# Second mixture's routing in tiles of 128 tokens in output order, batch by batch between the chunks of the attention

**Profiler page.** How to read it: one execution, slowest core, us unless ns; L and a number is a source line. 1 busy time by engine, 2 the same in 40 slices (tenths; PEclk the granted TensorE clock), 3 DMA queues, 4 the chain that set the end, 5 groups by cost and what they waited for, 6 DMA issues and landing times.

```text
span 825.9 us, 18791 instructions
## 1 busy us (share of the span) xinstructions
PE 624.2 (76%) x4430; PEld 532.9 (65%) x4431; DVE 460.5 (56%) x1652; ACT 440.0 (53%) x1585; POOL 387.1 (47%) x529
## 2 busy tenths in 40 slices
PE   3788850039999999346899984999967760899993
PEld 2567650039999999323445544999966760899993
DVE  4478753017777777599803453343446754355552
ACT  2456641028999999224633334577734440566662
POOL 4047777738888888666300000000003774366663
PEclk9755555559999999768999995899985555899998
DMA  6701112113333332344200116222121223333330
GB/s 238 219 31 54 52 57 77 54 52 94 94 90 90 90 90 81 115 156 134 68 22 19 49 51 214 75 74 68 49 102 46 100 103 123 105 107 106 98 97 9
DMA packets 64387, 73.38 MB, mean 89 GB/s; under 512 B 11605, under 2 KB 51289, under 8 KB 64085
## 3 DMA queue, kind: packets, MB, share of 16 engines
q1 hardware_dynamic: 53636, 49.53, 20.0%
q0 software_dynamic: 10704, 23.33, 8.3%
HBM read 40.14 MB, written 33.13 MB: 89 GB/s over the span
## 4 chain that ended last, share of the span: by engine, by line
PE 56%; POOL 14%; DVE 10%; issue 9%; ACT 4%; DMA 3%; SPq 1%; DVEq 0%; POOLq 0%; ACTq 0%
PE ps L1005 16%; POOL expert_slots L555 11%; PE ps L1021 10%; PE ps L1163 7%; PE ps L1145 4%; PE ps L933 2%; PE ps L1092 2%; PE ps L997 2%; PE ps L905 2%; PE ps L947 2%; DVE stat L1191 2%; PE ps L1094 1%; ACT catB L650 1%; PE ps L1126 1%; DVE X L1485 1%
## 5 line engine op out<-in xcount | busy, mean ns | idle before, releaser
L1005 PE MATMUL ps<-xT,uT 128*128 128x128 f32 x1288 | 174.1, 279 | 0.4
L1005 PEld LDWEIGHTS ps<-xT,uT 128*128 128x128 f32 x1288 | 159.6, 195 | 2.9 <-issue 2.6
L555 POOL DMA_INDIRECT expert_slots<-catB,pos x42 | 40.8, 972 | 230.9 <-DVE pos L1349 219.7
L581 POOL DMA_INDIRECT expert_results<-O,dest x105 | 109.3, 1041 | 29.8 <-issue 25.2
L997 PE MATMUL ps<-ident,XB 128*128 128x128 f32 x161 | 44.9, 279 | 70.0 <-DMA XB<-expert_slots 70.0
L1424 DVE SCALAR_TENSOR_TENSOR hid<-ps,uT,gate 128x128 f32<-128x128 f32 x210 | 63.9, 346 | 49.7 <-ACT gate L749 48.7
L555 POOL DMA_INDIRECT expert_slots<-travel,pos x63 | 60.9, 966 | 55.5 <-DVE pos L1349 36.9
L732 ACT ACTIVATE xT<-ps 128x128 f32<-128x128 f32 x161 | 45.5, 283 | 74.7 <-PE ps L997 63.6
L875 ACT ACTIVATE gram_dn<-ps 128x128 f32<-128x128 f32 x256 | 66.3, 323 | 35.4 <-PE ps L1149 35.4
L755 ACT ACTIVATE hid<-ps,uT 128x128 f32<-128x128 f32 x224 | 63.9, 368 | 33.6 <-PE ps L1005 33.6
L585 POOL DMA_INDIRECT out<-O,dest x56 | 56.1, 1001 | 42.2 <-POOL dest L566 25.5
(11 more groups left out here) (250 smaller groups left out, 1282.0 us busy)
## 6 DMA issues: line engine op xcount, KB each, us to landing
XB<-expert_slots SPq DMA_DIRECT2D x56, 130.0 KB
XB<-expert_slots SPq DMA_DIRECT2D x105, 66.0 KB
travel<-expert_results SPq DMA_DIRECT2D x14, 448.0 KB, 4.1
travel<-attention_x SPq DMA_DIRECT2D x32, 98.0 KB
travel<-attention_xf SPq DMA_DIRECT2D x32, 98.0 KB
gu_y<-in_wtab SPq DMA_DIRECT2D x1, 3088.0 KB, 16.7
X<-in_x SPq DMA_DIRECT2D x1, 2688.0 KB, 9.2
gu_y<-in_wtab SPq DMA_DIRECT2D x1, 2064.0 KB, 9.6
```

The source lines that it names most:

```text
L555: po.indirect_dma_start(out=slots[r], out_offset=bass.IndirectOffsetOnAxis(ap=pos[t][:, k, n:n + 1], axis=0), in_=TG[r][t][k][:, n, :], in ...
L581: po.indirect_dma_start(out=results, out_offset=bass.IndirectOffsetOnAxis(ap=dest[u][:, 0:1], axis=0), in_=O[u % OUT_SLOTS][:, :], in_offs ...
L1005: ins = mm(ps[2 + u % 4][:, c * BLK:(c + 1) * BLK], WB[u % W_SLOTS][:, c * P:(c + 1) * P], xT[u % 2][:, :], start=True, stop=True)
```

**Timings so far.**

| what | value |
|---|---|
| median of three runs | 827.96 us |
| the profiled execution | 827.63 us, its span 825.9 us |
| PE busy | 624.2 us (76%) |
| DVE busy | 460.5 us (56%) |
| ACT busy | 440.0 us (53%) |
| POOL busy | 387.1 us (47%) |
| chain that ended last | PE 56%, POOL 14%, DVE 10%, issue 9% |
| HBM traffic | read 40.14 MB, written 33.13 MB |

**Task.**

```python
def _attn(feat):
    a = feat / (jnp.linalg.norm(feat, axis=1, keepdims=True) + EPS_ATTN)
    a = jax.nn.relu(jnp.einsum('bcn,bdn->bcd', a, a))
    a = a / (jnp.sum(a, axis=1, keepdims=True) + EPS_ATTN)
    return a
...
a1 = _attn(xf)
x_5 = jnp.einsum('bcd,bdn->bcn', a1, xf).reshape(b, c, h, w)
a2 = _attn(x_0.reshape(b, c, h * w))
x_6 = jnp.einsum('bcd,bdn->bcn', a2, xf).reshape(b, c, h, w)
return _cbr(x_0 + x_5 + x_6, w6)
...
logits = xt @ Ws + bs
probs = jax.nn.softmax(logits, axis=-1)
prob_max = jnp.max(probs, axis=-1)
routes = jnp.argmax(probs, axis=-1)
...
out = jnp.einsum('te,etd->td', onehot, y)
out = out * prob_max[:, None]
...
x = x + _L0_conv_ref(_ln_c(x), L0_conv_labels, L0_conv_weight, L0_conv_bias)
t = _to_tokens(x)
t = t + _L0_ffn_ref(_ln_t(t), ...)
x = _from_tokens(t, x)
x = x + _L1_conv_ref(_ln_c(x), ...)
t = _to_tokens(x)
t = t + _L1_ffn_ref(_ln_t(t), ...)
x = _from_tokens(t, x)
```

**Change tried.** The sum of the attention is written to Z, which takes the place of X, in the order of the output: image by image, and the 49 pixels of one image side by side. A chunk of 8 images is then 392 adjacent columns, and three tiles of 128 tokens can be cut from what two neighbouring chunks have filled. Two chunks make a batch of 6 tiles (the eighth batch has 7). The routing of a batch is spread over four steps behind its chunks, and every engine's program is written out for 20 steps in all, 16 with a chunk. The residual can no longer be read from X, where a tile held other tokens: each group of X is stored to DRAM during the convolutions and read back for each batch, as rows of 128 tokens, into four places. The products of all chunks go to one PSUM bank, where two took turns before. The table for ScalarE's functions and the scaled weights w6 are loaded ahead of the attention.

```diff
 CHUNKS = B // CB
+BATCHES = CHUNKS // 2
...
 
...
@@ -168,7 +173,8 @@
         nrm = sb("nrm", [P, ROW])
         rnrm = [sb(f"rnrm{u}", [P, ROW]) for u in range(2)]
         H = sb("H", [P, ROW, C])
-        HT = sb("HT", [P, GW])
+        HT_A2 = sb("HT_A2", [P, ROW * RW1])
...
@@ -176,10 +182,7 @@
         at_gram = [gram_dn[:, :, :, :].rearrange("p u m c -> p (u m c)")[:, i * TGW:(i + 1) * TGW]
                    .rearrange("p (n c) -> p n c", c=RW) for i in range(4)]
 
-        TGW1 = ROW * RW1
-        at_cat = [catB_buf[:, i * TGW1:(i + 1) * TGW1].rearrange("p (n c) -> p n c", c=RW1) for i in range(3)]
-        at_cat.append(travel[:, 0:TGW1].rearrange("p (n c) -> p n c", c=RW1))
-        TG = [[at_travel[0:2], at_travel[2:4], at_gram[0:2], at_gram[2:4]], [[rows] for rows in at_cat]]
+        TG0 = [at_travel[0:2], at_travel[2:4], at_gram[0:2], at_gram[2:4]]
         YK = [[travel[:, (2 * u + k) * GW:(2 * u + k + 1) * GW] for k in range(2)] for u in range(2)]
...
 
-        XB = [sb(f"XB{u}", [P, RW1]) for u in range(UNR)]
+        XB_cols = sb("XB", [P, UNR * RW1])
+        XB = [XB_cols[:, u * RW1:(u + 1) * RW1] for u in range(UNR)]
+
+        row_homes = (pads_cols[:, 0:2 * HALF_TILES * RW1], XB_cols[:, 0:2 * HALF_TILES * RW1],
+                     travel[:, 4 * ATT_W:4 * ATT_W + 2 * HALF_TILES * RW1], HT_A2[:, :])
+        TG1 = [home.rearrange("p (n c) -> p n c", c=RW1) for home in row_homes]
...
@@ -335,20 +345,27 @@
         def sent(r, g):
 
             slot = g % ROW_SLOTS
-            before = sum(TOPK[r0] * len(range(slot, GROUPS, ROW_SLOTS)) for r0 in range(r))
-            return 16 * ROW * (before + TOPK[r] * (g // ROW_SLOTS + 1))
+            groups = len(range(slot, GROUPS, ROW_SLOTS)) if r == 1 else g // ROW_SLOTS + 1
+            own = sum(len(batch_tiles(k)) for k in range(slot, g + 1, ROW_SLOTS)) if r == 1 else 0
+            return 16 * (ROW * TOPK[0] * groups + own)
+
+        def half_tiles(k, h):
+
+            first = HALF_TILES * (2 * k + h)
+            return range(first, NPIX if (k, h) == (BATCHES - 1, 1) else first + HALF_TILES)
+
+        def batch_tiles(k):
+            return range(half_tiles(k, 0).start, half_tiles(k, 1).stop)
...
-
-            step(0, 0)
-            step(1, 1)
-            with eng.Fori(1, CHUNKS // 2) as i:
-                step(2 * i, 0)
-                step(2 * i + 1, 1)
+        def batch_at(step, lag):
+
+            return (step - lag) // 2 if step >= lag and (step - lag) % 2 == 0 and (step - lag) // 2 < BATCHES else None
+
+        STEPS = 2 * (BATCHES - 1) + 6
...
                 if g > 0:
                     store(a2_d, g - 1, (g - 1) % 2, c_a2, c_a2o)
...
+            def load_residual(k):
+
+                if k >= ROW_SLOTS:
+                    sp.wait_ge(s_scat[k % ROW_SLOTS], sent(1, k - ROW_SLOTS))
+                tiles = batch_tiles(k)
+                rows = tokens_d.rearrange("b (n c) -> (b n) c", c=C)[tiles.start * P:tiles.stop * P, :]
+                sp.dma_start(TG1[k % ROW_SLOTS][:, 0:len(tiles), AT_X:RW1],
+                             rows.rearrange("(t p) c -> p t c", p=P)).then_inc(s_resid[k % ROW_SLOTS], 16)
 
             for g in range(GROUPS):
...
-            with sp.Fori(1, CHUNKS // 2) as i:
-                load_att(2 * i, 0)
-                load_att(2 * i + 1, 1)
-
+            sp.wait_ge(s_saved, 16 * GROUPS)
+            for k in range(ROW_SLOTS):
+                load_residual(k)
+            for c in range(2, CHUNKS):
+                load_att(c)
+                if c % 2 == 0 and c // 2 - 1 >= ROW_SLOTS:
+                    load_residual(c // 2 - 1)
+            load_residual(BATCHES - 1)
 
             sp.wait_ge(a_app, CHUNKS)
...
+            def send_tiles():
+
+                for k in range(BATCHES):
+                    t = k % ROW_SLOTS
+                    po.wait_ge(R[1]["pos"], k + 1)
+                    po.wait_ge(R[1]["t"], k + 1)
+                    for n in range(len(batch_tiles(k))):
+                        po.indirect_dma_start(
+                            out=slots[1], out_offset=bass.IndirectOffsetOnAxis(ap=pos[t][:, 0, n:n + 1], axis=0),
+                            in_=TG1[t][:, n, :], in_offset=None).then_inc(s_scat[t], 16)
 
...
-            def relu_step(c, u):
-                for b in range(4):
-                    act.wait_ge(a_gram, 4 * c + b + 1)
-
-                    wait_from(act, a_app, c - 1)
-                    for m in range(4):
-                        k, i = divmod(m, 2)
-                        at = CB * k + image_of(b, i)
-                        ins = act.activation(gram[u][:, 4 * b + m, :], ps[b][:, m * P:(m + 1) * P], ACT.Relu,
-                                             accum_out=gsum[u][:, at:at + 1])
-                    ins.then_inc(a_relu, 1)
-
-            over_chunks(act, relu_step)
             act.wait_ge(s_wts2, 16 * 16)
             act.activation(perm[:, :], w6_s[:, :], ACT.Copy, scale=BN_SCALE).then_inc(d_w6, 1)
             act.preload_act_table_set("natural_log_exp_and_others")
-            route(1)
+            s1 = R[1]
+
+            def relu_bank(c, b):
+                u = c % 2
+                act.wait_ge(a_gram, 4 * c + b + 1)
+
+                wait_from(act, a_app, c - 1)
+                for m in range(4):
+                    k, i = divmod(m, 2)
+                    at = CB * k + image_of(b, i)
+                    ins = act.activation(gram[u][:, 4 * b + m, :], ps[b][:, m * P:(m + 1) * P], ACT.Relu,
+                                         accum_out=gsum[u][:, at:at + 1])
+                ins.then_inc(a_relu, 1)
+
+            def deviations_of(k):
+                act.wait_ge(s1["var2"], k + 1)
+                nt = len(batch_tiles(k))
+                act.activation(nrm[:, 0:nt], mv[1][:, 0:nt, 1], ACT.Ln, bias=eps_t[:, :]).then_inc(s1["ln"], 1)
+                act.wait_ge(s1["ln"], k + 1)
+                act.activation(sd[1][:, 0:nt], nrm[:, 0:nt], ACT.Exp, scale=-0.5).then_inc(s1["sd2"], 1)
+
+            def normalise_tokens(k):
+                rows = TG1[k % ROW_SLOTS]
+                act.wait_ge(s1["nm2"], k + 1)
+                scale_shift(1, lambda n: rows[:, n, AT_X:RW1], lambda n: rows[:, n, 0:C], len(batch_tiles(k))
+                            ).then_inc(s1["t"], 1)
+
+            def turned_tokens(k, h):
+                act.wait_ge(s1["ttr"], 2 * k + h + 1)
+
+                wait_from(act, s1["log"], k)
+                nt, at = len(half_tiles(k, h)), HALF_TILES * h
+                act.activation(H[:, at:at + nt, :].rearrange("p n c -> p (n c)"), ps[6][:, 0:nt * P],
+                               ACT.Copy).then_inc(s1["tt"], 1)
+
+            def exponents(k):
+                tiles = batch_tiles(k)
+                act.wait_ge(s1["best"], k + 1)
+                act.activation(wide[:, tiles.start:tiles.stop, :], wide[:, tiles.start:tiles.stop, :],
+                               ACT.Exp).then_inc(s1["exp"], 1)
+
+            def step(c):
+                new, ready, turned_k, chosen = (batch_at(c, lag) for lag in (2, 3, 4, 5))
+                if c < CHUNKS:
+                    relu_bank(c, 0)
+                if chosen is not None:
+                    exponents(chosen)
+                if turned_k is not None:
+                    turned_tokens(turned_k, 1)
+                if c < CHUNKS:
+                    relu_bank(c, 1)
+                if ready is not None:
+                    normalise_tokens(ready)
+                if c < CHUNKS:
+                    relu_bank(c, 2)
+                    relu_bank(c, 3)
+                if ready is not None:
+                    turned_tokens(ready, 0)
+                if new is not None:
+                    deviations_of(new)
+
+            for c in range(STEPS):
+                step(c)
             act.preload_act_table_set("gelu_and_others")
             experts(1)
...
+            def conv_tiles(c):
+                pe.wait_ge(a_z, c + 1)
+
+                wait_from(pe, s1["add"], c)
+                for i, tile in enumerate(half_tiles(c // 2, c % 2)):
+                    ins = mm(ps[5][:, i * P:(i + 1) * P], Z[:, tile * P:(tile + 1) * P], perm[:, :], start=True, stop=True)
+                ins.then_inc(s1["conv"], 1)
+
...
+            def step(c):
+                ready, turned_k, chosen = (batch_at(c, lag) for lag in (3, 4, 5))
+                if 1 <= c <= CHUNKS:
+                    apply(c - 1)
+                if turned_k is not None:
+                    logits_of(turned_k)
+                if chosen is not None:
+                    rank_tiles(1, chosen, len(batch_tiles(chosen)))
+                if 1 <= c <= CHUNKS:
+                    conv_tiles(c - 1)
+                if c + 1 < CHUNKS:
+                    gram_pair(c + 1, 0)
+                if ready is not None:
+                    turn_tokens(ready, 0)
+                if c + 1 < CHUNKS:
+                    gram_pair(c + 1, 1)
+                if ready is not None:
```

(193 more changed lines are left out.)

284 lines of the change are left out of this document (96 added, 188 removed).

**Outcome.** Run time went up by 2.5%.

The changed kernel takes 850.14 us (median of 4 runs, 843.97 to 852.01); the kernel before takes 828.42 us beside it. The ratio is 1.0254, with a 95% interval of 1.0198 to 1.0310: slower by about 22 us. The profiled execution has a span of 848.0 us, 22.1 more than before.

A forecast was written before the change was run, and what follows sets the result against it. The prediction took a serial loop through VectorE, about 9.7 us a step, as the bound: 15 steps to 664 to 667 us, plus about 21 for the last batch, reach 686 against 685.3; with about 2 us more, 830 us, range 808 to 850.

The forecast's parts named there:

- Both stretches on top of each other need at least 131 us of TensorE: Attention plus routing: TensorE's 98.93 us and about 32 us at full clock give some 131 us at best, against 181.5.
- The loop through VectorE makes a step of 9.7 us: Each interleaved step: products, addition, convolution or placing, residual, statistics, reciprocal and scaled features run serially, about 9.7 us with handovers.
- VectorE is nearly full in every second step: Interleaved steps of about 9.7 us: VectorE was claimed to be nearly full in every second one.
- 15 steps end at 664 to 667 us: Interleaved stretch: from the end of the first products at about 521 us, 15 steps end at 664 to 667 us.
- the fall of the clock as the way to 850 us: TensorE's products: about 2 us idle in each step; if its clock falls, products take longer and the time goes to 850.
- The last batch alone takes about 21 us: Behind the 15 steps: the last batch passes all stages with nothing beside it, about 21 us, against one group's 19.
- The experts are unchanged, and about 2 us come for storing and reloading the tokens: Outside the steps: experts unchanged; about 2 us added for residual rows ahead of the third chunk's loads and storing tokens.
- The other side, a step of 8.3 us and 807 us in all: Interleaved steps: VectorE's small instructions overlap TensorE better, a step takes 8.3 us at full clock, the kernel about 807.
- The rival that the new form or the DRAM round trip of the residual is what costs the time: Routing run apart: form with DRAM round trip costs the 22 us, interleaving gains; over 870 us, waits for residual loads.

**Why the prediction was right about the loop and wrong about the clock.**

The main cause of the measured outcome, 850.14 us for 828.42, is this: the routing was laid into each chunk's step so that the next products wait, through VectorE's program order, for the addition, the residual and the statistics of the chunk before. A step so takes 9.8 us at full clock, where a chunk alone took 5.8. That by itself uses up what the overlap saves: 15 steps grow by 4.0 us each and the last batch alone takes 21 us, together 81 us, where the routing behind the attention took 76.8. On top of it TensorE idles for 2 us in one go in nine of the 15 steps, its clock is at its lower level for all or a part of the products that follow, and the step becomes 11.0 us. With matmuls that nobody reads put into those waits, and nothing taken away, the kernel took 832.73 us: some 17 of the 21.7 us lost were the clock.

- **Both stretches on top of each other need at least 131 us of TensorE, and this is not what bounds them.** The direction was right: TensorE was busy for 133 of the 165 us of the 15 steps, part of it at half clock. At full clock its work is 16.0 us for two steps, which took 22.
- **The loop through VectorE makes a step of 9.7 us.** Right at full clock: 9.8 us was measured with the idle matmuls, and the six steps of the changed kernel whose products run at full clock take 9.78 us each. One term was too small: the addition takes 0.82 us and not 0.57, since it is now written image by image. It hardly shows in the sum, as the logits (1.26 us) run beside it: from the end of the products to the residual it is 2.15 us in the steps with logits, where the forecast had 2.1.
- **VectorE is nearly full in every second step.** It is not: it was busy for 7.5 us of the 12.9 of such a step, and of 9.7 us that would be three quarters. It set the step by its order and not by its load.
- **15 steps end at 664 to 667 us.** This is the step that failed. They ended at 685.4. The sum took full clock for all products (3.8 us each). They took about 5.4 us six times and about 7.0 us three times, 19.6 us more in all. The forecast had seen that TensorE idles about 2 us in each step (1.98 and 1.65 us in the two kinds of step), and had kept the fall of the clock as the way to 850 us, without working for that figure, and not as the likeliest case. It is what happened.
- **The last batch alone takes about 21 us.** Right: 21.0 us, from 685.4 to 706.4.
- **The experts are unchanged, and about 2 us come for storing and reloading the tokens.** The experts are (141.6 us behind the last positions, 140.6 before). The 2 us were not seen: the attention began at 504.8 us, before at 506.4, and no load stood in the chain behind its start. With the scaled features first, so that the third chunk is wanted sooner, the residual's loads ahead of it in the queue cost 4 us in the traces (from the start of the first products to the end of the second 18.5 us, and 14.5 with the third chunk's loads moved ahead); by the run times the gain of that move was 2 to 4 us and not clear of noise.
- **The other side, a step of 8.3 us and 807 us in all.** It didn't come. By the forecast's own terms 15 steps that are 1.4 us shorter take 21 us from its 830, which is 809 and not 807. With the features ahead of the residual a step took 9.2 us at full clock, 9.6 in the mean, and the kernel 828.88 us. ScalarE's program order then closed another ring.

The forecast was 830 us, 2 above the kernel before, with 808 to 850 as its range; the measured rise is 22, and the median lies 0.14 us past the upper end. The chances were 0.47 for slower and 0.40 for faster. The price of the clock was rightly in the range and wrongly out of the sum.

The Trainium skill, in "TensorE: Matmul & The Clock Gate" (Part 1: The HAM clock gate), says that the slow clock is the default and that activity releases it, and knows two levels, 1.2 and 2.4 GHz. This case's trace agrees: the products that took 7.0 us run at 0.52 after 2 us of idle time, and at 1.00 when matmuls without a use fill it.

The Trainium skill, in "PSUM — Partial Sum Buffer" (Engine vs sequencer instructions), says that the queues of ScalarE, VectorE and GpSimdE are strict FIFO. The trace agrees: the features of a chunk never waited for their relus in the 15 steps and were held only by standing behind the residual and the statistics in VectorE's program, and moving them ahead gained 21 us (850.14 to 828.88).

The rival that the new form or the DRAM round trip of the residual is what costs the time was tested by running the same routing behind the attention. That took 893.96 us with no residual load in the chain of its steady part, and the changed kernel has no DMA in its chain from the first products to the last positions. So the round trip is not the cause of the 22 us. The form is slow when it runs alone (a chunk takes 6.65 us and a batch 14.8), and the interleaving wins back 44 us of that, but not the whole. Whether another order of ScalarE's program would bring the step to TensorE's own 8.0 us was not tried.

**What to carry to other kernels.**

When two stages are laid on top of each other, write down the loop that each engine's program order closes through the others, and put first what the bottleneck engine waits for: here one reorder on VectorE was worth 21 us. Idle time of about 2 us ahead of TensorE's heaviest group is not just 2 us, as the group behind it can then run at half clock; price it as a part of the likeliest case. Filling such a wait with matmuls that nobody reads is a quick test of how much of a loss is the clock. Compare means over the same steps: the middle of a stretch flatters a kernel whose ends run at half clock.

**What was not expected of the hardware.**

- Fourteen float32 matmuls of 128 x 128 in each two steps, with no use, made the whole kernel 17.4 us faster (850.14 to 832.73 us).
- In the changed kernel the products took 3.78 us behind 0.8 us of idle time, and 5.43 or 7.04 us behind 2.0 us, without an exception in 15 steps. It is no rule: with the features first one group took 5.4 us behind 0.51 us, and with the waits filled one took 3.78 us behind 0.98 us and another 5.41 us behind 0.97 us.
- The addition of a chunk's products, 128 x 392 elements, takes 0.82 us written image by image and 0.55 us written pixel by pixel; its inputs are read in the same order in both.
